# Attention and feed-forward kernel: a new order of ScalarE, VectorE and TensorE work inside each slot

## The diff under test

Within a slot, ScalarE does the third exponential straight after the second, ahead of the copies of the attention output and of the queries (in the `TT_SLOT` the attention copy still comes first), and the hidden layer's copies last. VectorE copies the second transposed tile (`ptr_hi`) after the low half of the keys and the third maximum instead of ahead of them; both row norms of the `TT_SLOT` come ahead of the low keys, and residual and `finish_y` at the end of the slot. TensorE projects the queries of unit `u+2` right behind the product with the values, ahead of the other batch's work and of the wait for the second `ptr_hi` copy. The distinction between long and other slots is gone.

```diff
--- before.py
+++ after.py
@@ -440,26 +440,24 @@
                 keep_transposed(u, 1, ptr_lo if more else score_bank[2])
                 if more:
                     exp_tile(u + 1, 1)
-                    if u > 0:
-                        keep_attn(u - 1)
-
-                long_slot = u in XT_SLOTS or fb >= 0 and p in OUT_SLOTS or hidden_of(u) or has_second_layer(u)
-                if more and long_slot:
+
+                rows_slot = fb >= 0 and p == TT_SLOT
+                if more and not rows_slot:
                     exp_tile(u + 1, 2)
+                if more and u > 0:
+                    keep_attn(u - 1)
+                if more and rows_slot:
+                    exp_tile(u + 1, 2)
+                if u + 2 < UNITS:
+                    keep_q_hi(u + 2)
                 if u in XT_SLOTS:
                     keep_xT_hi(XT_SLOTS[u])
-                if hidden_of(u):
-                    keep_hidden(fb, hidden_of(u)[0])
-                if u + 2 < UNITS:
-                    keep_q_hi(u + 2)
-                if more and not long_slot:
-                    exp_tile(u + 1, 2)
-                if fb >= 0 and p == TT_SLOT:
+                if rows_slot:
                     keep_tT(fb)
                 if more:
                     exp_tile(u + 1, 3)
-                if b == LAST and hidden_of(u):
-                    keep_hidden(fb, hidden_of(u)[1])
+                for k in hidden_of(u):
+                    keep_hidden(fb, k)
 
             for t in range(TT):
                 act.wait_ge(tail_pv, t + 1)
@@ -586,43 +584,32 @@
                 if more:
                     row_max(u + 1, 0)
                     row_max(u + 1, 1)
-                keep_transposed(u, 1, ptr_hi if more else score_bank[3])
-                if more:
-                    row_rden(u + 1, 0)
-                if 0 < u and u + 2 < UNITS:
-                    keep_k_lo(u + 2)
-                if more and u + 2 < UNITS:
-                    row_rden(u + 1, 1)
                 if fb >= 0 and p == TT_SLOT:
                     norm2(fb, 0)
                     norm2(fb, 1)
+                if 0 < u and u + 2 < UNITS:
+                    keep_k_lo(u + 2)
                 if more:
+                    row_rden(u + 1, 0)
                     row_max(u + 1, 2)
-                if more and u + 2 == UNITS:
                     row_rden(u + 1, 1)
+                keep_transposed(u, 1, ptr_hi if more else score_bank[3])
                 if more:
                     row_max(u + 1, 3)
-
-                long_slot = u in XT_SLOTS or fb >= 0 and p in OUT_SLOTS or hidden_of(u) or has_second_layer(u)
-                if u in XT_SLOTS:
-                    keep_xT_lo(XT_SLOTS[u])
-                if fb >= 0 and p in OUT_SLOTS:
-                    residual(fb, p - OUT_SLOTS[0], ptr_hi)
-                if has_second_layer(u) and fb < LAST - 1:
-                    finish_y(fb)
-                if more and long_slot:
                     row_rden(u + 1, 2)
                 if u + 2 < UNITS:
                     keep_q_lo(u + 2)
-                if more and not long_slot:
-                    row_rden(u + 1, 2)
+                if u in XT_SLOTS:
+                    keep_xT_lo(XT_SLOTS[u])
+                if more:
+                    row_rden(u + 1, 3)
                 if u in (1, 3, 9):
                     dve.wait_ge(ld_x1, 16)
                     g = (1, 3, 9).index(u) + 1
                     stats1(g * TT, g * TT + TT)
-                if more:
-                    row_rden(u + 1, 3)
-                if b == LAST and has_second_layer(u):
+                if fb >= 0 and p in OUT_SLOTS:
+                    residual(fb, p - OUT_SLOTS[0], ptr_hi)
+                if has_second_layer(u):
                     finish_y(fb)
 
             residual(LAST, 0, tail_wo_bank[0])
@@ -813,6 +800,14 @@
                     if b == LAST and hidden_of(u - 1):
                         pe.wait_ge(hid_kept, fb * 2 + 2)
                     times_values(u - 1)
+                if u + 2 < UNITS:
+                    pe.wait_ge(lo_kept, 2 * u + 2)
+                    if u + 2 == 4:
+                        pe.wait_ge(wq_rest, 2)
+                    if (u + 2) % PAIRS == 0:
+                        pe.wait_ge(xT_lo_made, (u + 2) // PAIRS + 1)
+                    project_q(u + 2, ptr_lo)
+
                 pe.wait_ge(hi_kept, 2 * u + 2)
                 if u in XT_SLOTS:
                     transpose_x(XT_SLOTS[u])
@@ -823,13 +818,6 @@
                     hidden(fb, hidden_of(u)[0])
                 if has_second_layer(u) and fb < LAST - 1:
                     second_layer(fb, y_bank(fb))
-                if u + 2 < UNITS:
-                    pe.wait_ge(lo_kept, 2 * u + 2)
-                    if u + 2 == 4:
-                        pe.wait_ge(wq_rest, 2)
-                    if (u + 2) % PAIRS == 0:
-                        pe.wait_ge(xT_lo_made, (u + 2) // PAIRS + 1)
-                    project_q(u + 2, ptr_lo)
                 if b == LAST and hidden_of(u):
                     pe.wait_ge(attn_kept, u)
                     hidden(fb, hidden_of(u)[1])
```

## The program it belongs to

```python
def _L0_xattn_ref(x, context, Wq, Wk, Wv, Wo, bo):
    q, k, v = x @ Wq, context @ Wk, context @ Wv      # split into 16 heads of 64
    sim = jnp.einsum('bhid,bhjd->bhij', q, k) * SCALE
    attn = jax.nn.softmax(sim, axis=-1)
    out = jnp.einsum('bhij,bhjd->bhid', attn, v)
    return out.transpose(0, 2, 1, 3).reshape(B, Nq, INNER_DIM) @ Wo + bo

def _L0_ffn_ref(tgt, ...):
    h = jax.nn.relu(tgt @ w1[0] + b1[0])
    x = tgt + h @ w2[0] + b2[0]
    return layernorm(x) * gamma + beta

x = x + _L0_xattn_ref(_layernorm(x), ctx_768, ...)
x = x + _L0_ffn_ref(_layernorm(x), ...)
```

## The kernel as it stood

| | |
|---|---|
| time, median of 3 runs | 264.3 us (263.74 to 265.69) |
| profiled execution | 264.19 us, span 262.4 us, granted clock 0.997 |
| TensorE matmuls (PE) | 246.4 us busy, 94% of the span |
| TensorE weight loads (PEld) | 181.4 us, 69% |
| VectorE (DVE) | 195.1 us, 74% |
| ScalarE (ACT) | 193.1 us, 74% |
| GpSimd (POOL) | 177.2 us, 68% |
| chain that ended last | PE 75%, DVE 10%, ACT 8%, issue 2%, DMA 2% |

### One profiled run, no edit

The page is one execution under the profiler, slowest core; times in us unless marked ns, Lnnn a source line. Parts: engine busy times, 40 slices in busy tenths (PEclk is TensorE's granted clock), DMA queues, the critical chain, the costliest instruction groups (busy, mean ns, idle before and its releaser), DMA issues.

```text
span 262.4 us, 6455 instructions
## 1 busy us (share of the span) xinstructions
PE 246.4 (94%) x2480; PEld 181.4 (69%) x2480; DVE 195.1 (74%) x472; ACT 193.1 (74%) x479; POOL 177.2 (68%) x217
## 2 busy tenths in 40 slices
PE   7678999999999998999999998999999999899973
PEld 3456666676667786778767875777766876677863
DVE  2868878878887868777887668777787678878345
ACT  3577888888887777886788777888688667886520
POOL 1849896889656556887677565955478646855962
PEclk9999999999999999999999999999999999999998
DMA  6950000000000000000000000000000000000000
GB/s 183 261 156 2 2 2 0 2 0 4 0 2 2 2 2 0 2 0 2 2 0 22 0 2 2 2 0 2 2 0 2 21 2 0 1 4 2 2 20 20
DMA packets 5582, 4.87 MB, mean 19 GB/s; under 512 B 496, under 2 KB 4592, under 8 KB 5552
## 3 DMA queue, kind: packets, MB, share of 16 engines
q1 hardware_dynamic: 5440, 4.26, 6.0%
q10 hardware_dynamic: 112, 0.20, 0.3%
HBM read 3.93 MB, written 0.52 MB: 17 GB/s over the span
## 4 chain that ended last, share of the span: by engine, by line
PE 75%; DVE 10%; ACT 8%; issue 2%; DMA 2%; POOL 1%; POOLq 0%; DVEq 0%
PE pv_bank L726 20%; PE score_bank L701 16%; PE ptr_lo L713 11%; ACT probs L381 5%; PE ptr_hi L732 5%; DVE negmax L515 3%; PE ptr_hi L713 3%; PE ptr_hi L747 2%; PE proj_bank L662 2%; PE proj_bank L663 2%; DMA x_sb<-in_x 2%; PE proj_bank L664 2%; PE ptr_lo L662 2%; PE pv_bank L662 2%; PE pv_bank L663 2%
## 5 line engine op out<-in xcount | busy, mean ns | idle before, releaser
L247 POOL TENSOR_TENSOR probs<-probs,rden 128x512 f32<-128x512 f32 x128 | 130.8, 1041 | 68.9 <-DVE rden L520 68.5
L381 ACT ACTIVATE probs<-score_bank,negmax 128x512 f32<-128x512 f32 x128 | 87.8, 688 | 17.5 <-DVE negmax L515 17.3
L515 DVE TENSOR_REDUCE negmax<-score_bank 128x1 f32<-128x512 f32 x128 | 81.9, 681 | 0.7
L726 PE MATMUL pv_bank<-probsT,values 128*64 128x256 f32 x496 | 60.4, 385 | 0.0
L524 DVE COPY probsT<-ptr_hi 128x512 f32<-128x512 f32 x63 | 43.5, 691 | 15.7 <-PE ptr_hi L713 13.9
L713 PEld LDWEIGHTS ptr_lo<-ident,probs 64*128 64x128 f32 x504 | 37.2, 138 | 25.1 <-DVE q_lo L505 11.3
L713 PE MATMUL ptr_lo<-ident,probs 64*128 64x64 f32 x504 | 43.1, 226 | 5.8 <-ACT tT L397 2.3
L726 PEld LDWEIGHTS pv_bank<-probsT,values 128*64 128x64 f32 x496 | 32.8, 136 | 15.6
L713 PE MATMUL ptr_hi<-ident,probs 64*128 64x64 f32 x504 | 43.5, 226 | 0.0
L387 ACT ACTIVATE probsT<-ptr_lo 128x512 f32<-128x512 f32 x63 | 37.7, 599 | 3.4 <-PE ptr_lo L713 2.8
L713 PEld LDWEIGHTS ptr_hi<-ident,probs 64*128 64x128 f32 x504 | 37.1, 138 | 0.0
(11 more groups left out here) (178 smaller groups left out, 376.8 us busy)
## 6 DMA issues: line engine op xcount, KB each, us to landing
ctx_sb<-in_ctxT SPq DMA_DIRECT2D x1, 576.0 KB, 8.2
wq_sb<-in_Wq SPq DMA_DIRECT2D x2, 256.0 KB, 5.6
wo_sb<-in_Wo SPq DMA_DIRECT2D x1, 512.0 KB, 8.7
w_sb<-in_w SPq DMA_DIRECT2D x2, 256.0 KB, 7.1
wk_sb<-in_Wk SPq DMA_DIRECT2D x2, 192.0 KB, 5.5
wv_sb<-in_Wv SPq DMA_DIRECT2D x2, 192.0 KB, 5.6
x_sb<-in_x SPq DMA_DIRECT2D x1, 384.0 KB, 6.7
out<-out_sb SPq DMA_DIRECT2D x3, 128.0 KB, 2.1
```

The costliest lines, as they stand in the source:

```text
L247: nc.gpsimd.tensor_tensor(probs[:, u % 2, i, :], probs[:, u % 2, i, :], rden[:, u % 2, i:i + 1].to_broadcast([P, NK]), ALU.mult).then_inc( ...
L381: nc.scalar.activation(probs[:, u % 2, i, :], score_bank[i][:, :], ACT.Exp, bias=negmax[:, u % 2, i:i + 1], accum_out=den[:, u % 2, i:i + ...
L515: nc.vector.tensor_reduce(negmax[:, u % 2, i:i + 1], score_bank[i][:, :], AX_X, ALU.max, negate=True).then_inc(maxed, 1)
L726: ins = nc.tensor.matmul(pv_bank[cols(h, DH), 0:NQ], values[:, kt, c:c + DH], probsT[:, u % 2, h, kt, :], start=(kt == 0), stop=(kt == KT ...
```

## Timing with the edit

New time over old: 1.0086, so slower.

The changed kernel took 266.56 us (median of 4 runs, 265.35 to 268.49) against 264.06 us (4 runs): ratio 1.0086, 95% interval 1.0045 to 1.0127. A second set of runs gave 1.0105 (1.0060 to 1.0149). So it is about 1% slower, where 1.6% faster was forecast.

The account below looks back on a forecast made before the run. It took TensorE, issuing almost all the time, as the bound, with only its waits to win: 264.3 - 3.1 - 1.4 + 0.9 - 0.7 = 260.0 us, range 257.0 to 263.6 us.

Parts of the forecast that it names:

- The pause between scores and values' product: TensorE's 0.31 us wait in about ten slots without other-batch work should vanish as the fourth exponential ends earlier: 3.1 us won.
- ends just as the query projection does: Outside the row-transpose slots, VectorE's late copy was to end as TensorE finishes the queries; no loss entered the sum.
- The way that the forecast named as the strongest against it: Late VectorE copy 0.3 us late in each of 28 slots, costing 8 us: 268 us; slower by over 1% given 0.09.
- The first and last slots: At the first and last slots, an estimated 0.7 us more was to come off the time.
- The small pause on q_lo at a slot's start: Earlier query projection should remove TensorE's weight-load waits, 20 times, 0.05 to 0.1 us each: 1.4 us won in all.
- The three slots with row transposes: Old tT wait goes, but TensorE pauses for the copy before the keys, about 1.1 us each against 0.77: 0.9 us lost.
- The wait for tT: In the three row-transpose slots, TensorE's old wait, 2.3 us in three, was to go.
- the pause for the copy: In the row-transpose slots, TensorE was to wait about 1.1 us each for VectorE's second transposed tile before the keys.
- the two row norms: In the row-transpose slots, VectorE was to do both, 1.40 us, before copying the second transposed tile.
- The forecast of ScalarE's new order: With the third exponential ahead of the queries' copy, the fourth ends about 0.6 to 0.7 us earlier, removing TensorE's pause.

## Review

### Why the prediction was wrong

The change was forecast to win 4.3 us of 264.3, and it lost 2.5. The main cause is the late VectorE copy of the second transposed tile, which the forecast put at nothing. It costs TensorE 0.18 us in each ordinary slot (one that holds no work of the other batch), and in the first and the next to last slot it makes TensorE wait 0.83 and 0.71 us; so at a full clock (a mean granted clock of 0.996 or more) the changed kernel took 263.8 us and the kernel before 263.8 to 263.9, where 4.3 us less was forecast. The 2.5 us themselves are falls of TensorE's clock, and these went with the two long waits: with the copy early in the four slots at the ends alone, the changed kernel took 262.71 us (0.9948 of the kernel before).

Between the ends, undoing the late copy is not enough. With the copy early in all slots the kernel took 263.62 us (263.1 at a full clock), and the units between the ends took 0.6 us more than with the late copy, because other waits came in its place, in ordinary slots that for ScalarE's copy of the attention output, which the change had moved behind the third exponential. With the copy early and the attention copy ahead of that exponential it took 259.80 us (0.9837). The attention copy ahead of it with the VectorE copy left late was not run.

Point by point:

- **The pause between scores and values' product, in about ten slots, 3.1 us: right.** TensorE needed 1.12 us from the last score matmul to the first of the values' product in ten slots and about 0.82 in the others, and in the changed kernel 0.81 to 0.85 up to slot 29. Six of the ten are ordinary slots; they nevertheless shortened by only 0.13 us (6.70 to 6.57).
- **Outside the row-transpose slots the late copy "ends just as the query projection does": the step that failed.** It was read as costing nothing. In the slot at 40 us of the changed kernel the copy ended at 42.97 us, the last query matmul had started at 42.83 with 0.12 us to go, and the keys started at 43.03; the first key matmul then took 0.33 us to the next instead of 0.23. That is 0.18 us in an ordinary slot, and slots with output projection went from 8.17 to 8.37 us. Over 26 slots that is an estimated 4.7 us (26 x 0.18), more than the pause had given; the trace gives about the same: units 2 to 31 shortened by only 1.25 us, where the pause (3.0 us), the queries' wait (1.2 us) and the row-transpose slots (1.5 us) won 5.7 us, which leaves some 4.5. In slots with other work part of it is TensorE's new order and not the copy: with that order alone the slots with output projection took 0.05 to 0.09 us more. The way that the forecast named as the strongest against it, this copy 0.3 us late in 28 slots, happened at 0.6 of that size. With the copy put early the break between queries and keys was gone.
- **The first and last slots, 0.7 us won: wrong in sign.** There the other work of the slot is missing, so nothing covers the copy. TensorE waited 0.83 us in slot 0 and 0.71 us in slot 30. Moving the copy early there took the time at a full clock from 263.8 (one execution) to 262.5 us.
- **The small pause on q_lo at a slot's start, 0.05 to 0.1 us in 20 places, 1.4 us in all: near in sum, by luck.** In ordinary slots the step from the last value matmul to the first transpose was 0.32 us before and after; its label only changed from q_lo to "issue". But in slot 0 and the three slots that transpose `x` the queries really were late, and the step went from 0.71 and 0.58 to 0.59 us to 0.31 to 0.32. In two slots with the second layer it went from 0.53 and 0.52 to 0.32. That is 1.6 us in six places, for the most part much larger than the forecast's.
- **The three slots with row transposes, 0.9 us lost: wrong in sign.** (By its own figures, three times 1.1 less 0.77, it is 1.0 us.) They shortened from 7.59 to 7.10 us each, 1.5 us won. The wait for tT went, and the pause for the copy was 0.35 us (query to key matmul 0.47 us instead of 0.12), not 1.1, because the two row norms were mis-sized: forecast by their 1.40 us of before, they took 0.59 us in their new place (see the last section).
- **The clock was not in the forecast at all.** Without it the sum of the slots was nil, though for the changed kernel that rests on one execution of ten (263.83 us). The 2.5 us in the medians are executions in which the granted clock fell to 0.50 for some microseconds: 9 of 10 of the changed kernel, against 23 of 52 of the kernel before run beside the experiments. The trace shows the fall at 255 us in one execution (11 matmuls in 2 us where there had been 21) and at 25 us in another, each time after TensorE had waited more than once. Small matmuls that kept TensorE busy in the tail alone left 8 of 12 executions fallen. Taking away the waits of slots 0 and 30 left 3 of 12, where the changed kernel fell in 5 of 6 and the kernel before in 5 of 17 run beside it. Denser packing of the slots doesn't explain it, as the fastest version (259.80 us) packs them more densely and fell in 1 of 4. These are few executions; which of the two waits matters more, and why the same waits bring the clock down in one execution and not in the next, stays open.

The forecast of ScalarE's new order missed one more thing, hidden by the late copy: the third exponential waits for its maximum (0.53 us), and the attention copy behind it holds up the value projection. With the copy early alone, ordinary slots took 6.70 us again, as in the kernel before, because TensorE lost 0.27 us there. With the attention copy ahead of that exponential they took 6.41. In the changed kernel the late copy lets VectorE take that maximum earlier, and the attention copy is out of the way in time; so the late copy saved that 0.27 us and cost 0.18. TensorE's new place for the queries is no gain by itself: alone it took 266.55 us (ratio 1.0062), since the hidden layer's copy then made the queries late.

On the clock, the page "TensorE: Matmul & The Clock Gate" of the Trainium skill, section "What's actually happening", says that the array's clock is set by how busy TensorE has lately been. The traces agree as far as they go: the clock was at 0.50 at 256 to 258 us after four waits of 0.29 to 0.53 us since 251.5 us, and at 0.52 at 26 to 28 us after TensorE had been busy 0.68 us of the 2 us from 22 us on. But the kernel before has the same four waits in its tail and was at 1.00 there, so the waits seen here do not settle when the clock falls.

### What to carry to other kernels

When an engine's copy moves behind other work, and another engine waits for it right behind a matmul, "ends at the same time" is a loss: here 0.18 us in an ordinary slot, as the next weight load also starts with its matmul and no longer ahead of it. Look at the slots with the least other work, at the start and the end of the loop: there the same move cost 0.83 and 0.71 us, and the falls of the clock went with these waits. Ahead of an operation that itself waits for a third engine, put the copy that fits into that wait: with the VectorE copy early, the attention copy moved so won 0.29 us in each ordinary slot (6.70 to 6.41). And when one wait is taken away, look for the next: between the ends the late copy, once undone, only uncovered another.

### What the hardware showed beyond that

The same two row norms on VectorE (128x128, both operands in SBUF) took 1.40 us before, while GpSimd was normalising the probabilities, and 0.59 us after, with GpSimd idle. By instruction the longest went from 1079 ns to 470 ns. GpSimd before (the two norms run from 160.12 to 161.52 us beside it), and VectorE and GpSimd after:

```profile
159.41 2.04 POOL L247 TENSOR_TENSOR probs<-probs,rden 128x512 f32<-128x512 f32 x2 [1.30 <-DVE rden L520]
```

```profile
157.64 0.59 DVE L490 TENSOR_SCALAR t_sb<-x,mv,rs 128x128 f32<-128x128 f32 x2
```

```profile
158.98 3.03 POOL L247 TENSOR_TENSOR probs<-probs,rden 128x512 f32<-128x512 f32 x3 [3.49 <-DVE rden L518]
```

The page "SBUF — State Buffer" of the Trainium skill, section "Who interferes with whom", says that VectorE's `tensor_scalar` in a two-port mode and GpSimd exclude each other for the length of an instruction. The traces agree for the second norm: in all three places where the pair ran beside GpSimd's pair it took the time of a GpSimd instruction (1076 to 1079 ns, against 1041 on average), and at 160 us it ended 0.07 us after GpSimd's second one (161.52 against 161.45 us). The first norm, beside the end of GpSimd's first instruction, took 0.40 us. So the busy time of such an operation says little on what it takes elsewhere.
